# Order of TensorE's work in a deform tile: next tile's banks first, the offsets' maximum two banks later

### What is the reference?

```python
# layer 1: x = x + conv3x3(x_def, W_conv) + b, with x_def from
offsets = conv3x3(gn(x), W_off)               # 2 per element
cy = clip(offset_y + row, 0, h - 1); cx = clip(offset_x + column, 0, w - 1)
x_def = bilinear sample of gn(x) at (cy, cx)
# layer 3: cosine similarities, conv3x3 for 9 offsets and masks, then
val = bilinear sample of x at 9 points, times mask
out = einsum('bckhw,ock->bohw', val, weight) + bias
```

### What was edited?

In `offset_tile` (TensorE) the wait for `u_max` and the matmul of the maximum go from the head of the tile to its third place, after two of the next tile's banks; at each place the bank now comes ahead of the sampling step. In the deform loop of VectorE the wait for that matmul and the reduce of its row go from behind place 0 to behind place 4 (row `ia == 3`). With PLACES the steps stay where they were: step 0 at place 0, steps 1, 2, 3 at places 2, 3, 4, the group's end at place 5. TensorE's order in a sampling tile was: maximum, step 0, bank 0, bank 1, step 1, bank 2, step 2, bank 3, step 3. It becomes: bank 0, step 0, bank 1, maximum, bank 2, step 1, bank 3, step 2, step 3.

```diff
                         place(0)
-                        v.wait_ge(max_tr, t + 1)
-                        ch.own(ch.after().tensor_reduce(mxrow, ps[0:1, 4, 0:128], AX.X, ALU.max))
                         dst = pad1_2[:, bass.ds(y0 + 1, DROWS), 1:1 + HW]
...
                             place(ia + 1)
+                            if ia == 3:
+                                v.wait_ge(max_tr, t + 1)
+                                ch.own(ch.after().tensor_reduce(mxrow, ps[0:1, 4, 0:128], AX.X, ALU.max))
                             b0, b2, b3 = b3, b0, b2
...
                 def offset_tile(e, j, following):
                     t = j + 6 * e
-                    pe.wait_ge(u_max, t + 1)
-                    pe.matmul(ps[0:1, 4, 0:128], mx, ident[:, :], start=True, stop=True).then_inc(max_tr, 1)
                     for at in range(6):
-                        for gi, s in PLACES[tiles_groups[e]][at]:
-                            steps_of(j + G_TAPS[e], (s,))
+                        if at == 2:
+                            pe.wait_ge(u_max, t + 1)
+                            pe.matmul(ps[0:1, 4, 0:128], mx, ident[:, :], start=True, stop=True).then_inc(max_tr, 1)
                         if at < 4 and following is not None:
                             if at == 0:
                                 pe.wait_ge(off_read, t + 2)
                             offset_bank(*following, at)
+                        for gi, s in PLACES[tiles_groups[e]][at]:
+                            steps_of(j + G_TAPS[e], (s,))
```

### What does the profiler show before the change?

How to read it: one execution, slowest core, us unless ns; L and a number is a source line. 1 busy time by engine, 2 the same in 40 slices (tenths; PEclk the granted TensorE clock), 3 DMA queues, 4 the chain that set the end, 5 groups by cost and what they waited for, 6 DMA issues and landing times. The chain is left out here.

```text
span 10446.9 us, 89660 instructions
## 1 busy us (share of the span) xinstructions
PE 5525.6 (53%) x26226; PEld 3413.6 (33%) x26226; DVE 6560.3 (63%) x7317; ACT 2132.9 (20%) x3588; POOL 6276.7 (60%) x5206
## 2 busy tenths in 40 slices
PE   4544756577755546577765536577765532222122
PEld 3322324355522224355522224355522211111111
DVE  5799546699945446699945456699945443333333
ACT  2233322223302212233302212223302200000000
POOL 0000017677766457677766457677766467777777
PEclk8876877788877767788877767788877765555555
DMA  2000123322233333322233333322233333333333
GB/s 65 18 0 0 57 82 96 104 76 77 76 102 105 96 104 97 104 75 77 77 103 107 94 104 97 104 77 77 76 99 105 96 97 97 97 97 97 97 97 89
DMA packets 444326, 887.26 MB, mean 85 GB/s; under 512 B 119200, under 2 KB 269046, under 8 KB 441076
## 3 DMA queue, kind: packets, MB, share of 16 engines
q0 software_dynamic: 248832, 679.81, 22.3%
q1 hardware_dynamic: 191860, 129.65, 4.3%
q10 hardware_dynamic: 3456, 75.50, 1.7%
HBM read 763.04 MB, written 121.53 MB: 85 GB/s over the span
## 5 line engine op out<-in xcount | busy, mean ns | idle before, releaser
L616 POOL DMA_INDIRECT gathered_corners<-gather_table,metas x5184 | 6268.4, 1209 | 4145.8 <-issue 2944.9
L675 DVE TENSOR_TENSOR gathered_corners<-gathered_corners,metas 128x2304 f32<-128x2304 f32 x432 | 1105.5, 2559 | 1857.8 <-DMA gathered_corners<-gather_table,metas 1732.7
L1254 PE MATMUL ps<-ident,sampled 128*128 128x128 f32 (+1 forms) x2160 | 497.3, 385 | 2731.3 <-DVE sampled L680 2599.9
L1053 ACT COPY sampled_by_channel<-ps 128x512 f32<-128x512 f32 x576 | 337.5, 586 | 4728.1 <-PE ps L1254 3116.9
L1254 PEld LDWEIGHTS ps<-ident,sampled 128*128 128x128 f32 (+1 forms) x2160 | 332.1, 186 | 2950.1 <-issue 2456.7
L1325 PE MATMUL ps<-region,woff 128*128 (+1 forms) x3456 | 1180.8, 498 | 23.6 <-ACT region L1038 23.6
L1251 PE MATMUL ps<-ident,weighted_corners 128*128 128x128 f32 (+1 forms) x5760 | 854.7, 317 | 252.0 <-DVE weighted_corners L673 249.9
L1251 PEld LDWEIGHTS ps<-ident,weighted_corners 128*128 128x128 f32 (+1 forms) x5760 | 810.5, 219 | 336.3 <-issue 204.4
L844 DVE TENSOR_TENSOR work<-work 128x768 f32<-128x768 f32 x960 | 889.2, 954 | 17.7 <-ACT work L1116 11.1
L1325 PEld LDWEIGHTS ps<-region,woff 128*128 128x128 f32 x3456 | 654.0, 192 | 498.8 <-issue 47.7
L1238 PE MATMUL ps<-sampled_by_channel,w 128*64 128x256 f32 x2880 | 731.1, 474 | 22.0 <-ACT sampled_by_channel L1054 14.4
(11 more groups left out here) (206 smaller groups left out, 6943.7 us busy)
## 6 DMA issues: line engine op xcount, KB each, us to landing
gathered_corners<-gather_table,metas POOLq DMA_INDIRECT x5184
x_after_layer<-region ACTq DMA_DIRECT2D x8, 4608.0 KB, 12.6
gather_table<-tabst SPq DMA_DIRECT2D x192, 192.0 KB, 2.4
region<-in_x_dram ACTq DMA_DIRECT2D x12, 1536.0 KB
region<-x_after_layer ACTq DMA_DIRECT2D x4, 4608.0 KB, 16.2
res<-x_after_layer SPq DMA_DIRECT2D x144, 128.0 KB
out_dram<-ob SPq DMA_DIRECT2D x144, 128.0 KB
indices_and_weights<-region SPq DMA_DIRECT2D x24, 540.0 KB, 4.6
```

The source lines that it names most:

```text
L616: pool.indirect_dma_start(out=G[:, s % NG, k, :], out_offset=None, in_=table, in_offset=bass.IndirectOffsetOnAxis(ap=idx[:, s * KK + k:s * ...
L675: ch.own(ch.after().tensor_tensor(Gs, Gs, w.unsqueeze(2).to_broadcast([128, 4 * KK, C]), ALU.mult))
L1254: mm = pe.transpose(out_m, V[:, s % 2, 128 * m:min(128 * m + 128, KK * C)], ident[:, :])
```

### What were the times without the change?

| what | value |
|---|---|
| median of 3 runs | 10460.39 us |
| profiled execution, its own time | 10448.65 us |
| its span | 10446.9 us |
| VectorE busy | 6560.3 us (63%) |
| GpSimd busy | 6276.7 us (60%) |
| TensorE matmul busy | 5525.6 us (53%) |
| ScalarE busy | 2132.9 us (20%) |
| mean granted TensorE clock | 0.734 |

### What happened to the run time?

The edit hardly moved the run time (+0.5%).

The changed kernel takes 10506.57 us (median of 12 runs) against 10454.27 us of the kernel before (12 runs): ratio 1.005, interval 1.0036 to 1.0065, some 52 us more. The profiled execution took 10498.68 us with a span of 10497.0 us. From here on one number is used beside the whole time, the deform sum: in each of the four pairs the time from the first to the last tile's first instruction (L826), 44 tile periods in all. It was 2762.1 us before and 2823.8 us after, 61.7 us more: 4.1 us of it in the tiles without sampling, 57.6 us in the 33 sampling tiles that have a following tile (2167.6 to 2225.2 us).

The account below looks back on a forecast made before the run. VectorE was taken to bound the deform stage, paying in full for a later projection. 66 us from step 3's slower turns and 4 us from tiles without sampling gave 70 us more: 10530 us, range 10490 to 10560.

Parts of the forecast that it names:

- mechanism for the main loss: TensorE before step 3: with bank 3 ahead of step 2 it idles 4.5 to 5 us, step 3's turn slows; 66 us.
- The size of the slow turn: Step 3's turn on TensorE grows by 1.6 to 2.5 us in 33 sampling tiles: 33 x 2.0 = 66 us.
- a granted clock of 0.74: TensorE in the tile without banks: a stretch of one turn after idle ran below the full 2.4 GHz.
- the reduce at the fourth row: VectorE: the maximum's 0.28 us reduce is moved, not dropped, and costs as much at the fourth row.
- if the clock held, or the turn hid: Other side, TensorE's turn of step 3: only the tile head's saving remains, 10 us gained, 10450 us; faster 0.04.
- The tiles without sampling: VectorE in 12 tiles: ScalarE's wait grows by the 0.68 us saved, the reduce comes on top, 4 us.

### Why was the prediction right, and what it missed?

The forecast was 10530 us, slower, and 10506.57 us was measured, inside the range of 10490 to 10560 us. Its mechanism for the main loss was right; it left GpSimd out altogether, and that this did not show in the time was luck. Below, a sampling tile is one of the 33 deform tiles that carry a group of sampling and have a following tile; step 3 is the group's last step, its turn the 40 matmuls that TensorE does on it, and the deform sum the time of the 44 deform tiles that have a following one.

**The main cause.** The changed kernel is slower because TensorE runs out of work before step 3. The bank that used to lie between the turns of steps 2 and 3 now lies ahead of step 2, TensorE idles 4.9 to 6.1 us, and step 3's turn starts at 1.2 GHz (granted clock over two such turns 0.76 and 0.66): from its start to the projection 7.00 us instead of 4.66 us. VectorE waits for that projection at the end of each tile (L688), and this wait grew from 48.5 to 108.1 us over 33 tiles, which covers the 57.6 us that these tiles grew by. With the banks' order changed alone the wait grew by 83.0 us and the deform sum by 82.5 us; with only the last bank put back between the two turns the wait was 46.9 us; and with seven filler matmuls in the gap and the changed order kept, it was 58.7 us.

**The size of the slow turn.** The forecast took 1.6 to 2.5 us more a turn from a tile without banks and counted 33 x 2.0 = 66 us; the idle time ahead of it was foreseen as 4.5 to 5 us and was 5.5 us on average, the turn grew by 2.34 us and the tiles by 57.6 us, 1.75 us each. Two terms make up for the difference of 0.6 us a tile: the turn now starts 0.12 us behind the weighing instead of 0.34 us, as no bank is in its way, and the moved reduce, 0.3 to 0.4 us, lies inside the wait. The forecast gives a granted clock of 0.74 for a turn like those of the last tile, behind 4 to 5 us of idling. That clock was read over another turn, step 1's in a tile with banks, which took 6.48 us behind 2.37 us of idling.

**The step that failed: the reduce at the fourth row.** The forecast said that the maximum's reduce on VectorE, moved from the tile's head to behind step 3's weighing, "costs as much" there, and that if the clock held, or the turn hid, 10 us would be gained. Neither held. In the time of VectorE it was cheaper: it hides in the wait for the projection, and with the maximum moved alone undisturbed tiles took 65.0 instead of 65.5 us. But behind it GpSimd's gather issue lasts 4.35 us instead of 1.43 us. A single extra reduce of 0.28 us at that place in the old kernel, with nothing else changed, made it 53 us slower, with 48.0 us of waits for gathers. GpSimd had little to give: before, it waited 3.6 us a tile for buffers, with the extra reduce 1.0 us.

**Why that did not show in the result.** The two costs do not add. The slow turn stretches a sampling tile from 65.7 to 67.4 us, and in that time GpSimd catches up: with the same 4.36 us issue in all 36 tiles with sampling, no gather was late in the changed kernel, and GpSimd waited 3.5 us a tile for buffers, as before. When the clock's loss was taken away (bank put back, steps ahead of the banks, or seven filler matmuls in the gap), 44 to 60 us of waits for gathers came in its place, GpSimd's own waits fell under 1 us a tile, and the kernels stayed 0.51 to 0.64% slower. So the moved reduce is not what the changed kernel's trace loses time to, but it is what a kernel would lose time to that had the first cause mended.

**The tiles without sampling.** Forecast 4 us for 12 tiles, measured 4.1 us for the 11 that are counted (594.5 to 598.6 us): the wait for ScalarE took up what the head saved, and the reduce came on top.

### What carries over to other kernels?

Before work is moved ahead in an engine's queue, ask what it filled: a piece of spare work between two short pieces on the path can be what keeps TensorE at 2.4 GHz, and moving it costs more than its own time. An undo experiment that restores one wait and not the time has found a second limit close behind the first; look for a wait that only the variant has, and then add the suspected cost alone to the old kernel. A tiny instruction of VectorE beside a busy gather queue is not priced by its own duration: compare the lengths of GpSimd's issues around it, and ask how much an engine beside the critical one still waits in a tile (3.6 us of 65.7 us for GpSimd here): what is added to it beyond that comes out as a wait of the critical one.

### What did the runs show of the hardware that was not expected?

- A reduce of 0.28 us between two VectorE instructions lengthened the first gather issue that begins behind it from 1.43 to 4.35 us, one row earlier to 7.8 us, while at the tile's head, where the kernel before has it, it did not. With the extra reduce the long issue begins 0.88 us after the first product behind the reduce (2275.35 and 2274.47), which is when VectorE starts the second of the two; in the kernel before it began 1.20 us after (2272.64 and 2271.44). That alone does not make an issue long: behind step 1's weighing in the kernel before one begins 0.89 us after the first product and takes 0.95 us.

```profile
2707.93 1.88 DVE L844 TENSOR_TENSOR work<-work 128x768 f32<-128x768 f32 x2
2708.82 0.95 POOL L616 DMA_INDIRECT gathered_corners<-gather_table,metas  x1 [4.62 <-DVE weighted_corners L673]
```

- The two kinds begin a few nanoseconds apart. The changed kernel has 36 issues of either kind at that point of two such products: the 36 that begin 880 to 886 ns after the first product last 4.35 us, and the 36 that begin 886 to 891 ns after it last 0.95 us. Behind the second kind VectorE's next product begins 0.93 us after the one before it and behind the first kind 0.87 us after, so in the second kind it was VectorE that waited. The kernel with the extra reduce shows the same (36 long ones at 875 to 885 ns, 5 short ones at 888 to 891 ns). No run moved the start of an issue by itself.
- The page SBUF — State Buffer in the Trainium skill, section "SBUF: two separate sides", states that VectorE and GpSimd share a pair of ports by an exclusive lock, which the one that starts first holds for its whole instruction, and that a DMA issued from GpSimd can stall behind a VectorE instruction in a two-port mode, since its descriptors can't be written. The trace agrees that the two meet: an issue takes 0.95 us beside an idle VectorE and mostly 1.43 us beside its two-input products. It differs in how long one waits: the 4.35 us issue lasted over four whole products and most of a fifth (the second of the two at 2274.47, the one at 2276.20 and the three at 2277.07), not over one. That the lock is what holds it is not shown.
- The same kernel had spans of 10446.9 and 10537.6 us in two profiles, with deform sums of 2762.1 and 2762.3 us: the stretches between and behind the deform stages carry the spread, 70 us of the 90.7 us between and ahead of them and 20 us in the sampling of the last pair.
